# A transformer block with adaptive layer norm: output-projection weights and second modulation rows prepared in the first step

### Which function is being tuned?

```python
def _L0_attn_ref(x, Wq, Wk, Wv, proj_w, proj_b):
    q = jnp.einsum('bxy,iyk->bxik', x, Wq).reshape(h, b, t, hs)      # k, v alike; h=16, b=4, t=1024, hs=64
    wei = jnp.einsum('hbqd,hbkd->hbqk', q, k) * hs ** (-0.5)
    wei = jax.nn.softmax(jnp.where(causal, wei, -jnp.inf), axis=-1)
    out = jnp.einsum('hbqk,hbkd->hbqd', wei, v).reshape(b, t, h * hs)
    return out @ proj_w.T + proj_b

def _L0_ffn_ref(x, w_gate, w_up, w_down):
    def fp4_linear(x, w):   # both operands quantized to FP4 in blocks of 16, and back
        return jnp.einsum('bsk,nk->bsn', fp4_quant_dequant(x), fp4_quant_dequant(w))
    h = jax.nn.silu(fp4_linear(x, w_gate)) * fp4_linear(x, w_up)
    return fp4_linear(h, w_down)

x = L0_attn_x                                                        # 4 x 1024 x 256
mod = (_silu(L0_c) @ L0_wmod).reshape(4, 6, 1, -1)
sa, ca, ga, sb, cb, gb = (mod[:, j] for j in range(6))
ga = (2 * (ga >= 0) - 1) * jnp.maximum(jnp.abs(ga), 0.25)            # gb alike
h = _layernorm(x) * (1 + ca) + sa
x = x + ga * _L0_attn_ref(h, Wq, Wk, Wv, proj_w, proj_b)             # proj_w 256 x 1024
h = _layernorm(x) * (1 + cb) + sb
x = x + gb * _L0_ffn_ref(h, w_gate, w_up, w_down)                    # w_gate, w_up 704 x 256
```

### What does the change do?

The two chunks of the output projection's weights ("PW") are no longer loaded into place, transposed and split in the prologue; they become the first and the fourth of seven chunks prepared in the first two steps, between those of the feed-forward weights, which are cut as 3, 4 and the rest in place of 4, 3 and the rest. The second modulation's rows (`modulation_rows2`, with the constant ones of `v_pos` at its end) move from VectorE's prologue to tick 7 of its first step, and their store to a tick of the DMA queue's first step. TensorE's wait for those rows now stands ahead of the first PW transpose. The tables of the first step are set anew on all engines, and so are the ticks of the weights' preparation; the steady steps keep theirs but for one tick of `tok` on ScalarE.

```diff
--- before.py
+++ after.py
@@ -83,15 +83,15 @@
     "max0": [948, 962, 999, 1006, 1083, 1110, 1250, 1378], "trans_max0": [1558],
     "proj": [164, 282, 536, 840, 920, 1056], "trans_qk": [187, 328, 661, 862], "trans_h": [1195],
     "trans_o": [364, 527], "proj_o": [495, 565], "trans_h2": [922], "gate": [997, 1086], "up": [1000, 1309],
-    "trans_hq": [1506, 1730], "down": [1707, 1796], "prepare": [188, 582, 1012, 1432, 1533],
+    "trans_hq": [1506, 1730], "down": [1707, 1796], "prepare": [237, 742, 890, 912, 1253, 1866, 1881],
 }
 PE_FIRST = {
    
-    "scores": [1, 28, 114, 299, 363, 416, 482, 636, 651, 757, 809, 823, 841, 994, 1094, 1158, 1190, 1209, 1240, 1554],
-    "values": [174, 181, 273, 633, 635, 673, 681, 792, 805, 891, 955, 1011, 1073, 1204, 1303, 1317, 1408, 1469, 1545, 1600],
-    "max1": [36, 100, 191, 208, 245, 301, 357, 420], "trans_max1": [669],
-    "max0": [991, 1025, 1082, 1316, 1353, 1442, 1494, 1535], "trans_max0": [1593],
-    "proj": [45, 222, 419, 542, 772, 1144], "trans_qk": [93, 274, 481, 614], "trans_h": [1515],
+    "scores": [69, 266, 297, 318, 403, 484, 614, 725, 806, 891, 905, 1013, 1034, 1038, 1050, 1185, 1291, 1346, 1503, 1507],
+    "values": [284, 338, 392, 538, 546, 585, 755, 852, 960, 991, 1068, 1085, 1110, 1135, 1280, 1471, 1495, 1529, 1597, 1611],
+    "max1": [178, 231, 436, 451, 495, 529, 610, 675], "trans_max1": [776],
+    "max0": [843, 893, 923, 1022, 1040, 1045, 1174, 1404], "trans_max0": [1506],
+    "proj": [30, 43, 328, 456, 1063, 1132], "trans_qk": [37, 126, 336, 514], "trans_h": [1434],
 }
 PE_END = {
    
...
@@ -125,13 +125,13 @@
     "norm1": [827], "oT": [302, 368], "residual": [425, 503], "norm2": [569],
     "quant_h2": [602, 615, 624, 678], "h2T": [801], "hidden0": [994, 1071, 1080, 1212, 1313],
     "hidden1": [1376, 1402, 1433, 1455, 1524], "hqT": [1454, 1622], "result": [1818],
-    "quant_w": [20, 66, 77, 98, 243, 373, 517, 782, 787, 852, 998, 1025, 1030, 1095, 1238, 1346],
-    "prepare": [491, 677, 1194, 1339, 1591],
+    "quant_w": [52, 80, 182, 241, 242, 383, 1099, 1158, 1209, 1272, 1362, 1468, 1636, 1731, 1739, 1759],
+    "prepare": [498, 619, 703, 717, 1344, 1783, 1843], "rows2": [7],
 }
 DVE_FIRST = {
-    "max1": [169, 222, 236, 242, 250, 281, 386, 655], "max0": [885, 1002, 1083, 1146, 1308, 1345, 1439, 1499],
-    "normalize": [275, 906, 1073, 1580], "qk": [229, 300, 452, 756], "stats1": [664], "norm1": [719],
-    "h": [1598],
+    "max1": [68, 263, 354, 358, 391, 463, 543, 572], "max0": [705, 714, 820, 1027, 1062, 1075, 1335, 1401],
+    "normalize": [449, 990, 1197, 1605], "qk": [9, 82, 297, 579], "stats1": [655], "norm1": [1068],
+    "h": [1455],
 }
 DVE_END = {
     "max1": [68, 74, 170, 239, 265, 299, 357, 472], "normalize": [293, 724, 864, 1601], "oT": [302, 368],
...
@@ -152,11 +152,11 @@
 SP_AT = {
     "x": [649], "dup_q": [1143, 2059], "dup_k": [659], "v_store": [782, 1238], "v_load": [1468], "m1": [567],
     "m0": [1427], "o_store": [561, 1173, 1235, 1546], "o_load": [56], "x_again": [547], "y": [1940],
-    "prepare": [713, 973],
+    "prepare": [535, 785, 806, 1099], "row2": [54],
 }
 SP_FIRST = {
-    "x": [534], "dup_q": [991, 1500], "dup_k": [625], "v_store": [1006, 1194], "v_load": [1311], "m1": [731],
-    "m0": [1563], "o_store": [806, 1215, 1233, 1583],
+    "x": [632], "dup_q": [1459, 2054], "dup_k": [646], "v_store": [1080, 1392], "v_load": [1552], "m1": [700],
+    "m0": [1324], "o_store": [674, 922, 1109, 1543],
 }
 SP_END = {
     "o_store": [561, 1173, 1235, 1546], "m1": [567], "o_load": [56], "x_again": [547], "y": [1940],
@@ -390,9 +390,9 @@
 
 
         GUC = 2 * FF // P
-        CH = ([("W", n, 1) for n in range(3 * EC)] + [("PW", n, 1) for n in range(EC)]
-              + [("GU", 0, 4), ("WD", 0, 1), ("GU", 4, 3), ("WD", 1, 1), ("GU", 7, GUC - 7)])
-        FIRST = 4 * EC
+        CH = ([("W", n, 1) for n in range(3 * EC)]
+              + [("PW", 0, 1), ("GU", 0, 3), ("WD", 0, 1), ("PW", 1, 1), ("GU", 3, 4), ("WD", 1, 1), ("GU", 7, GUC - 7)])
+        FIRST = 3 * EC
 
         def banks(n):
 
@@ -401,7 +401,7 @@
             return [range(b, min(b + per, blocks)) for b in range(0, blocks, per)]
 
 
-        PLACE = [0, 1, 2, 4, 0, 1] + [2, 1] + [2, 3, 5, 3, 2]
+        PLACE = [0, 1, 2, 4, 0, 1] + [2, 5, 3, 2, 2, 3, 2]
         assert len(PLACE) == len(CH)
 
         def staged(n):
@@ -625,6 +625,9 @@
                 now, old = (order(q, SP_FIRST, SP_AT, SP_END) for q in (p, p + -1))
                 for s in range(TICKS):
                     if prep is not None:
+                        for i in due(SP_AT, "row2", s + TICKS * prep):
+                            sp.wait_ge(prep_dve, MOD_STEPS)
+                            sp.dma_start(row2_scr, mod_row2).then_inc(row2_out, 16)
                         for i in due(SP_AT, "prepare", s + TICKS * prep):
                             load_weights(FIRST + 3 + i)
                     if nxt2:
@@ -670,26 +673,21 @@
             sp.wait_ge(prep_pe, 2)
             load_mod(2)
 
-            load_weights(6)
             load_x(Pair(0, 1))
 
             sp.wait_ge(prep_dve, MOD_A)
             sp.dma_start(row1_scr, mod_row1).then_inc(row1_out, 16)
             load_rows1(Pair(0, 0))
             dup_k(Pair(0, 0))
-            load_weights(7)
+            load_weights(FIRST)
             sp.dma_start(pb_row[:, :], proj_b.partition_broadcast(P)).then_inc(in_pb, 16)
             for g in range(2):
                 if SP_AT["dup_q"][g] < TICKS:
                     dup_q(Pair(0, 0), g)
             v_store(Pair(0, 0), 0)
-            load_weights(FIRST)
+            load_weights(FIRST + 1)
             v_store(Pair(0, 0), 1)
-            load_weights(FIRST + 1)
             load_weights(FIRST + 2)
-
-            sp.wait_ge(prep_dve, MOD_STEPS)
-            sp.dma_start(row2_scr, mod_row2).then_inc(row2_out, 16)
 
             sp.wait_ge(ones_ok, 2)
             v_load(Pair(0, 0))
@@ -926,9 +924,7 @@
             evac_qk(Pair(0, 0), 3)
             split_hi(5)
             evac_tok(Pair(0, 0), 4)
-            split_hi(6)
             evac_tok(Pair(0, 0), 5)
-            split_hi(7)
             evac_hT(Pair(0, 1))
             evac_m(Pair(0, 0), 0)
             run(step, act)
@@ -1177,6 +1173,8 @@
                 now, old = (order(q, DVE_FIRST, DVE_AT, DVE_END) for q in (p, p + -1))
                 for s in range(TICKS):
                     if prep is not None:
+                        for i in due(DVE_AT, "rows2", s + TICKS * prep):
+                            modulation_rows2(prep_chain)
                         for i in due(DVE_AT, "quant_w", s + TICKS * prep):
                             quantize_weights(QCHUNKS[QPART[i][0]], QPART[i][1])
                         for i in due(DVE_AT, "prepare", s + TICKS * prep):
@@ -1223,15 +1221,12 @@
             split_lo(4)
             split_lo(5)
             statistics1(p1)
-            modulation_rows2(prep_chain)
             normalize1(p1)
             maxima(p0, 0, 0)
             maxima(p0, 0, 1)
-            split_lo(6)
             maxima(p0, 0, 2)
             maxima(p0, 0, 3)
             maxima(p0, 0, 4)
-            split_lo(7)
             maxima(p0, 0, 5)
             lo_hT(p1)
             maxima(p0, 0, 6)
@@ -1257,6 +1252,8 @@
 
             def trans_weights(n):
                 kind = CH[n][0]
+                if n == FIRST:
+                    pe.wait_ge(prep_dve, MOD_STEPS)
                 if kind == "PW":
                     pe.wait_ge(in_w[n], loaded(n))
                 elif kind == "WD":
@@ -1580,13 +1577,10 @@
             now(max_scores(p0, 0, 0))
             now(max_scores(p0, 0, 1))
             now(project(p0, 5))
-            pe.wait_ge(prep_dve, MOD_STEPS)
-            trans_weights(6)
             now(max_scores(p0, 0, 2))
             now(max_scores(p0, 0, 3))
             now(trans_h(p1))
             now(max_scores(p0, 0, 4))
-            trans_weights(7)
             now(max_scores(p0, 0, 5))
             now(max_scores(p0, 0, 6))
             now(max_scores(p0, 0, 7))
```

More of the change, by code:

```diff
@@ L106 @@
     "exp": [12, 34, 136, 211, 324, 379, 418, 457, 482, 557, 584, 696, 705, 859, 906, 929, 988, 1055, 1272, 1537],
-    "m1": [447], "m0": [1562], "tok": [125, 187, 407, 570, 809, 893], "qk": [151, 292, 437, 630], "h": [1206],
+    "m1": [447], "m0": [1562], "tok": [125, 188, 407, 570, 809, 893], "qk": [151, 292, 437, 630], "h": [1206],
     "oT": [238, 294], "h2T": [739], "tanh": [883, 918], "hqT": [1380, 1659],
-    "prepare": [410, 637, 1040, 1150, 1222],
+    "prepare": [308, 786, 858, 934, 1254, 1771, 1787],
 }
 ACT_FIRST = {
-    "exp": [58, 138, 162, 286, 339, 357, 683, 699, 700, 707, 711, 712, 713, 717, 738, 749, 834, 928, 1079, 1338],
-    "m1": [705], "m0": [1504], "tok": [131, 182, 371, 627, 719, 1075], "qk": [180, 334, 604, 684],
-    "h": [1506],
+    "exp": [197, 314, 364, 372, 472, 566, 589, 672, 821, 921, 934, 993, 1135, 1138, 1147, 1181, 1278, 1352, 1399, 1525],
```

(6 more changed lines are left out.)

### What did one profiled run look like?

How to read it: one execution, slowest core, us unless ns; L and a number is a source line. 1 busy time by engine, 2 the same in 40 slices (tenths; PEclk the granted TensorE clock), 3 DMA queues, 4 the chain that set the end, 5 groups by cost and what they waited for, 6 DMA issues and landing times.

```text
span 1734.1 us, 32014 instructions
## 1 busy us (share of the span) xinstructions
PE 1685.4 (97%) x11466; PEld 1534.7 (89%) x11466; DVE 1379.2 (80%) x3377; ACT 722.4 (42%) x1430; POOL 237.0 (14%) x528
## 2 busy tenths in 40 slices
PE   6789999999999999999999999999999999999997
PEld 3679999999999999999999999999999999999986
DVE  6868878788877878887787887888888778788865
ACT  4334444444444444444444444444444444444430
POOL 1221111111111011111111111111111111111010
PEclk9789999999999999999999999999999999999999
DMA  8232232232233233223223322322322332232210
GB/s 199 56 85 58 69 77 62 71 83 74 62 77 86 56 80 83 64 60 89 66 64 92 80 60 67 77 65 68 90 70 62 86 77 59 74 83 68 56 47 25
DMA packets 188302, 126.82 MB, mean 73 GB/s; under 512 B 153064, under 2 KB 167400, under 8 KB 186096
## 3 DMA queue, kind: packets, MB, share of 16 engines
q1 hardware_dynamic: 188144, 124.78, 28.7%
HBM read 53.15 MB, written 37.77 MB: 52 GB/s over the span
## 4 chain that ended last, share of the span: by engine, by line
PE 92%; DVE 4%; issue 2%; DMA 2%; ACT 1%; SPq 0%; POOL 0%; POOLq 0%; DVEq 0%; ACTq 0%
PE po L1390 25%; PE mx L1345 9%; PE sT L1370 9%; PE sT L1368 9%; PE pF L1288 7%; PE pF L1290 5%; PE pF L1292 5%; PE pS L1288 5%; PE pS L1290 5%; PE pS L1292 5%; PE pS L1322 3%; PE pF L1410 2%; DMA area<-v_scr 1%; PE pF L1464 1%; PE mx L1352 1%
## 5 line engine op out<-in xcount | busy, mean ns | idle before, releaser
L1390 PEld LDWEIGHTS po<-area 128*128 128x128 f32 x4608 | 681.5, 193 | 28.9 <-DMA area<-v_scr 4.0
L1390 PE MATMUL po<-area 128*128 128x65 f32 x4608 | 668.1, 260 | 3.7 <-DMA area<-v_scr 2.6
L1071 DVE CUSTOM_DVE_ANT_0 mx<-mx,mask_b 128x128 f32<-128x128 f32 (+7 forms) x512 | 390.0, 767 | 123.0 <-PE mx L1345 113.9
L846 ACT ACTIVATE area<-sT 128x512 f32<-128x512 f32 (+1 forms) x640 | 346.5, 556 | 312.0 <-PE sT L1370 308.8
L1368 PE MATMUL sT<-q_st,k_st 128*128 128x512 f32 (+3 forms) x768 | 292.4, 381 | 4.0 <-issue 2.3
L1370 PE MATMUL sT<-q_mx,k_one 65*128 65x512 f32 (+3 forms) x768 | 285.6, 384 | 0.0
L1345 PE MATMUL mx<-k_st,q_st 128*128 128x512 f32 (+4 forms) x768 | 267.3, 387 | 9.3 <-DVE m_col L1071 9.0
L739 POOL TENSOR_SCALAR_AFFINE_SELECT area<-area 128x128 f32<-128x128 f32 (+1 forms) x384 | 138.6, 364 | 766.4 <-ACT area L846 765.9
L831 ACT COPY tok<-pS 128x512 f32<-128x512 f32 x188 | 111.1, 591 | 245.6 <-PE pS L1292 245.6
L1288 PE MATMUL pS<-w_hi,h_hi 128*128 128x512 f32 x376 | 156.2, 415 | 5.8 <-DVE w_lo L1024 2.9
L1368 PEld LDWEIGHTS sT<-q_st,k_st 128*128 128x128 f32 x768 | 147.0, 191 | 16.4 <-issue 2.5
(11 more groups left out here) (172 smaller groups left out, 2717.7 us busy)
## 6 DMA issues: line engine op xcount, KB each, us to landing
k_st<-k_st SPq DMA_DIRECT2D x32, 512.0 KB, 4.1
q_mx<-q_st SPq DMA_DIRECT2D x64, 256.0 KB, 3.2
v_scr<-tok SPq DMA_DIRECT2D x64, 256.0 KB, 2.0
area<-v_scr SPq DMA_DIRECT2D x64, 256.0 KB, 3.6
o_scr<-o_pos SPq DMA_DIRECT2D x128, 128.0 KB, 2.4
area<-o_scr SPq DMA_DIRECT2D x32, 512.0 KB, 3.3
xs<-in_L_attn_x_dram SPq DMA_DIRECT2D x32, 128.0 KB, 2.1
xr<-in_L_attn_x_dram SPq DMA_DIRECT2D x32, 128.0 KB, 2.1
```

What stands on the lines that cost most here:

```text
L846: a.activation(probs[:, k % SLOTS, 0:UCOLS[u]], sT[:, k % 2, 0:UCOLS[u]], ACT.Exp, scale=SCALE).then_inc(exp_ok, 1)
L1071: v.tensor_tensor_reduce(src, src, mask_b[:, (NT - 1 - t) * P:], 1.0, -3e38, ALU.add, ALU.max, accum_out=m_col[:, g, t:t + 1]).then_inc(mx ...
L1390: last = mm(po[:, t % 4, :], probs[:, k % SLOTS, o + P * i:o + P * (i + 1)], v_pos[:, p.par, g, kt, :], start=(u in (0, 3) and i == 0), st ...
```

### What were the times without the change?

| | |
|---|---|
| time, median of 3 runs | 1736.83 us (1733.28 to 1738.2) |
| profiled execution, its own time | 1735.93 us |
| its span in the profile | 1734.1 us |
| TensorE matmul (PE) busy | 1685.4 us, 97% |
| TensorE weight load (PEld) busy | 1534.7 us, 89% |
| VectorE (DVE) busy | 1379.2 us, 80% |
| ScalarE (ACT) busy | 722.4 us, 42% |
| GpSimd (POOL) busy | 237.0 us, 14% |
| chain that ended last | PE 92%, DVE 4%, issue 2%, DMA 2%, ACT 1% |

### What happened to the run time?

Run time went up by 0.6%.

The changed kernel took 1747.74 us (median of 7 runs, 1742.16 to 1749.49) against 1736.83 us, a ratio of 1.006 with a 95% interval of 1.0042 to 1.0077: 10.9 us slower. Its profiled execution took 1743.73 us with a span of 1741.8 us, so it shows only 7.8 us of the loss; part of this text is about the rest.

The account below looks back on a forecast made before the run. TensorE was taken to bound the steady part, and waits the stretch from 48.46 to 130 us. Of 7.4 us leaving the prologue 5 to 6 should remain: 1736.8 - 5.8 = 1731.0 us, range 1720 to 1741.

Parts of the forecast that it names:

- The steady part: From 130 us to 1650 us, TensorE busy 1517.33 of 1520.00 us: claimed unaltered, merely starting earlier or later.
- VectorE leaves the prologue 7.4 us earlier, so the maxima end near 41 us: Prologue: about 4.8 us of modulation rows and two pairs of low halves at 1.29 us a pair leave VectorE.
- First scores near 49 us: Behind the prologue: rows' 4.8 us again, 1.0 us issue, about 1.9 us landing; scores 2 us earlier than before.
- TensorE fills the gap with projections: Ahead of the first scores: the next pair's projections, first in TensorE's order, move some 5 us of work into the gap.
- VectorE's work only moves into its 20.7 us of idle in the first step: First step: VectorE work leaving the prologue is only moved there, into 20.7 us of VectorE idle.
- The strongest other side, 1742 us, by two or three more waits of 2 us: First step: quantization and rows2 between maxima starve TensorE at half clock, eating the gain; slower by over 0.3% given 0.17.

### Why was the prediction wrong?

The prediction was 1731.0 us, 5.8 us faster, from 7.4 us of VectorE work leaving the prologue. The kernel became 10.9 us slower. The steady part, as forecast, did not change: 1488.7 of 1490 us busy at full clock. Everything lies ahead of it: up to 160.18 us before and 168.20 us after, with 670 matmul records in both, the changed kernel's profiled execution loses 8.0 us, and behind it 1573.92 us became 1573.60 us.

**The main cause.** The new order of the first two steps left TensorE with more waits, and with a lower clock. Of the 8.0 us in the traces 5.6 us are TensorE's added idle time, and in the other 2.4 us the same matmuls took longer. The idle time from 30 us to the steady part went from 20.1 to 25.7 us (8.8, 2.3, 6.4, 2.6 us in four stretches of equal matmul work before; 6.4, 5.7, 7.4, 6.1 us after). The amount of work is not the cause, as VectorE was busy for 1379.2 us in all before and 1378.3 us after. The one part of the loss that was measured alone is the preparation of the last two chunks of the feed-forward weights, which moved from the first step into the second: with only its ticks made late in the old kernel, that took 1739.8 us, ratio 1.0022 (1.0011 to 1.0034), against 1.006 for the whole change. That is 3.7 us of the 10.9.

**The clock.** TensorE's granted clock is one of two levels, 2.4 and 1.2 GHz. Over its executions the old kernel had a mean of 0.9885 of full speed, the changed one 0.9840. Among executions of one and the same kernel (93 of ten kernels, each taken from its own kernel's mean) a clock lower by 0.001 goes with 1.15 us more, correlation -0.85. By that the 0.0045 stand for 5.2 us of the 10.8 us between the means, and 5.6 us are left, as much as the added idle in the trace. The two profiled executions, with clocks of 0.987 and 0.985, lie closer together: 2.3 us by the same figure, against the 2.4 us that their matmuls took longer. This is a split by correlation, not by an experiment, and nothing shows that the idle time is the same in the executions without a trace. It also cuts across the late chunks' 3.7 us: with only these made late in the old kernel the mean clock was 0.9860 against 0.9883, 2.6 us by the same figure. One run bears on the clock, weakly: with 14 matmuls put into a wait of 3.2 us, the clock stayed at 1.00 from 100 to 120 us, where it had been 0.80 and 0.84, and the median was 1744.5 us in place of 1747.7 us, but the intervals overlap, and its profiled execution took 1748.9 us, with half clock elsewhere.

Step by step:

- *VectorE leaves the prologue 7.4 us earlier, so the maxima end near 41 us.* Wrong, the first step that failed. The transpose behind the last maximum moved from 48.46 to 45.40 us, 3.1 us. The 2.6 us of low halves had run wholly in gaps: from the first to the last of these maxima it is 11.1 us before and 11.2 us after. Of the 4.8 us of rows 3.1 us arrived at the first maximum (35.97 to 32.86 us), as VectorE then waited 0.74 us for GpSimd and 0.66 us for TensorE. Between its statistics at 30.2 us and the last maximum, VectorE idled 7.2 us after the change (0.74, 0.66, 2.00, 1.11, 0.71, 0.61 and 1.32 us), as maxima alternate with TensorE's products, at a mean clock of 0.56 from 40 to 50 us.
- *First scores near 49 us.* Wrong: 54.96 us, later than the old 51.10 us. The rows stood alone on VectorE from 45.20 to 50.05 us, the row of maxima was sent at 51.21 us, and TensorE's new order had a second projection ahead of the scores, which waited 2.11 us for the first q half. The order held the scores, not the rows: from the transpose of the maxima to the scores it was 2.6 us before and 9.6 us after, still 9.6 us with the rows back in the prologue, and 4.4 us with two units of scores put ahead of that projection besides, which cut its wait to 0.33 us.
- *TensorE fills the gap with projections.* Half right. It did one, then waited. Idle in this stretch grew from 2.3 to 5.7 us.
- *VectorE's work only moves into its 20.7 us of idle in the first step.* Wrong in kind. The first step had idle time, but the order moved other work out of it, the last chunks, and the prediction did not follow those ticks, though the diff had them: the last four parts of VectorE's quantization went from ticks 1030 to 1346 to ticks 1636 to 1759, and a step has 1600. The distance between the third and the fourth row of maxima grew from 23.75 to 35.40 us.
- *The strongest other side, 1742 us, by two or three more waits of 2 us.* This was what happened in kind: TensorE's longest waits are 3.21 us for quantized rows late in the first step and 3.09 us for halves of weights in the second. Its 4 to 6 us of waits are the 5.6 us of idle that the traces show. It was given too small a size, since it has no term for matmuls that take longer (2.4 us in the traces, 5.2 us between the means by the correlation), and too small a chance.

**What fell on the way.** That the crowding of the last chunks costs, and could be undone by spreading them, was tested three times without success: spread 1747.3 us, transposes alone later 1751.1 us, nearly all of the last chunk's quantization left out 1748.8 us. Late halves hold something wherever they stand, first the transposes of the chunk behind them, then, with those moved, the q half behind them on VectorE (2.74 us) and the output projection's transposes, which need the same PSUM bank (2.26 us). Putting the second modulation's rows back alone gave 1748.8 us. In the profiled executions with the quantization left out and with these rows back, TensorE idled 2.7 and 3.7 us less than in the changed kernel up to the steady part, and ran 10 us without any idle at half clock. Nor did less idle time there arrive whole at the end: without that quantization, waits behind DMA transfers in the steady part took 2.5 us more than in the changed kernel's execution.

**What stays open.** Why the clock stayed at half there. How the 7.2 us that are not the late chunks divide between the moved rows, the moved projection weights and the first step's new order: the trace shows new idle behind the prologue (3.4 us), but no kernel with one of these undone was faster beyond its interval, and the old first-step order was not tried in the changed kernel.

### What carries over to other kernels?

Work taken out of a prologue is worth what the next engine waits less, not its own duration: follow the alternation between the two engines to the first operation of the next stage. When a diff sets orders anew, read every moved tick, above all of work whose consumer comes late; a piece delayed into a stage that has no slack costs there, even if the stage it left got faster (with the late chunks alone, one row of maxima came 3.6 us earlier and the next 5.7 us later). And where an engine's clock falls with its waits, compare executions by idle time and granted clock apart, since one profiled execution can show 2.7 us less idle in its first stages and no less time.

### What did the runs show of the hardware?

TensorE ran at half clock while it was busy without a gap: clock 0.50 with 10.00 of 10.00 us busy from 120 to 130 us in the kernel with the modulation rows put back into the prologue (half clock for 27.3 us on end, from 111.4 us, with TensorE busy for 26.1 us of them), and from 110 to 120 us in the one with the last chunk's quantization left out. Ahead of the first of these falls it had waited 3.21 us, from 107.1 to 110.3 us; in the changed kernel the fall behind the same wait lasted 6.8 us, from 106.1 to 112.9 us. The Trainium skill (TensorE: Matmul & The Clock Gate, "What's actually happening") says that activity releases the throttle; these stretches do not agree in an obvious way, and the measurement decides. The same page ("Seeing it yourself") warns that the monitor has been seen stuck low (at K=1/4) for 50 us and more, and that its events are not always reliable; here the level is a half, and the durations agree with the granted clock, 0.63 us for a matmul of 512 columns against 0.39 us at full clock. Both in the kernel with the rows put back:

```profile
104.78 0.39 PE L1286 MATMUL pS<-w_lo,h_hi 128*128 128x512 f32 x1
...
127.99 0.63 PE L1286 MATMUL pS<-w_lo,h_hi 128*128 128x512 f32 x1
```

Two VectorE operations grew while GpSimd worked on another tensor, and one of GpSimd's while VectorE did. Timeline of the changed kernel, VectorE and then GpSimd:

```profile
94.69 0.20 DVE L948 TENSOR_SCALAR qsc<-amax 128x64 f32<-128x64 f32 x1
...
102.47 1.22 DVE L958 TENSOR_TENSOR rows<-rows,area 128x1024 f32<-128x1024 f32 x1
...
120.53 1.21 DVE L948 TENSOR_SCALAR qsc<-amax 128x64 f32<-128x64 f32 x1
...
125.32 1.23 DVE L956 TENSOR_TENSOR rows<-rows,area 128x1024 f32<-128x1024 f32 x1
126.58 2.29 DVE L958 TENSOR_TENSOR rows<-rows,area 128x1024 f32<-128x1024 f32 x1
```

```profile
120.00 1.69 POOL L753 TENSOR_TENSOR hq<-hq,wd_cc 128x704 f32<-128x704 f32 x1
...
125.45 2.35 POOL L756 TENSOR_TENSOR hq<-hq,wd_sc 128x704 f32<-128x704 f32 x1
```

The first two lines are the same operations of the chunk before, with GpSimd at rest: 0.20 and 1.22 us. The grown 0.20 us ended 0.05 us after GpSimd's operation did. GpSimd's last one began 0.13 us behind a VectorE operation that ended at 126.55 us and took 2.35 us; with the last chunk's quantization left out it took 1.39 us. The Trainium skill (SBUF — State Buffer, "SBUF: two separate sides") tells of a port pair shared by the two engines as an exclusive lock, which blocks the later one for the whole instruction; on VectorE's side that holds for operations with two inputs in SBUF, as the second here, and for those in a mode that uses both ports, and no run here shows whether the first was in one. By that rule VectorE waits till GpSimd ends and then takes its usual time, which would end the two at 121.89 and 129.02 us; the trace, with 121.74 and 128.87 us, agrees within 0.15 us.
